# Decoder layer: the last group's second half in two parts of 256 tokens, relu of these parts on VectorE, and a new order of steps

## Chip, cores and metric

The kernel runs on one core of a Trainium2 chip. The metric is the device time in microseconds (us) of one execution. TensorE (PE), VectorE (DVE), ScalarE (ACT) and GpSimd (POOL) each run their own instruction stream in order; SyncE (SP) issues the DMAs. The streams meet only in semaphores.

## What is computed

32 sequences of 64 tokens, model width 128, in float32; 2048 tokens in all. Three sub-layers follow one another, each with a residual sum and a layer norm behind it:

```
x = _layernorm(x + _L0_attn_ref(x, ...))    # S4D long convolution, then gelu
x = _layernorm(x + _L0_xattn_ref(x, ...))   # 8 gated experts: relu(x proj_in) proj_out, weighted by gate
x = _layernorm(x + _L0_ffn_ref(x, ...))     # feed-forward 128 -> 512 -> 128 with a sine term
...
hidden = jnp.einsum('bsd,df->bsf', x, W1) + b1
q = hidden + quantum_phase * (w_imag * jnp.sin(theta + hidden * 0.1)) * 0.1
return jnp.einsum('bsf,fd->bsd', relu(q), W2) + b2
```

## The kernel before

Tokens are worked in 4 groups of 512 (4 tiles of 128 each). After a head of some 36 us (weights, the convolution's spectrum, the first group's norm) comes one long loop over steps u = 0, 1, 2, ... that all engines write out by hand. Block t of the expert stage (64 blocks, 16 per group, one 128-wide slice of an expert for 512 tokens) has its first product at step u = 4t and its second product (`LAG` = 4) at step 4(t+4). For one block PE does three matmuls (high and low halves of weight and data, `three`, L1032), DVE the relu times the gate (`gate_block`, L869), ACT the high half (`high`, L595), POOL the low half (`low`, L477), PE the second three matmuls (L1087). The rings `gated`, `hb_h` and `hb_l` hold 5 blocks, and the three banks `h_ps` let PE be 3 blocks ahead of DVE.

All other work is slipped in between blocks by the table `AT` (L37): it has for each stage the steps at which the stage stands, one entry per group or per feed-forward piece. Every engine goes through the steps in order and at step u issues what is due there, so an entry moves an instruction in its own engine's stream alone; an instruction that stands earlier than what it waits for holds its engine. Stages that are spoken of here:

- `mul_ue` to `mul_vo` (DVE, L788): four multiplications per group with the convolution's spectrum, read and written in SBUF; `inverse` (PE), `gelu` (ACT), `z1`, `stats1`, `var1` (DVE), `rstd1` (POOL) finish the first sub-layer of groups 1 to 3. `mask` (DVE, L762) makes the gates.
- `o_evac` (ACT, L632) copies the expert sum out of PSUM, when the group's last second product is done; `o_turn` (PE) transposes it, `z2`, `stats2`, `var2` (DVE), `rstd2` (POOL, a power: `inv_std`, L466), `norm2` (DVE), `x2_turn` (PE), `x2_high` (ACT), `x2_low` (DVE) are the second norm and the transpose back.
- the feed-forward has 4 pieces of 128 hidden units per group: `f_first` (PE, three matmuls), `f_whole` (ACT, L603: whole turns), `f_frac` (DVE, L886), `f_sine` (ACT, L614), `f_mix` (DVE, L894), `f_relu` (ACT, L621), `f_second` (PE, one float32 matmul, two records, L1119).
- `y_evac` (ACT, L661), `out_turn` (PE), `z3`, `stats3`, `var3` (DVE), `rstd3` (POOL), `norm3` (ACT; the last group half on ACT, half on DVE) and the store (SP) are the third norm.

`PARTS` (L104) lists the pieces of tokens that the second half (from `o_evac` on) is worked in: one per group. The feed-forward's PSUM banks come from `F_BANK` (L204). So the last group goes through a chain of some 29 us behind the last expert product in whole groups of 512 columns. `keep_clock` (L972) issues idle matmuls.

Of the kernel before, what the change touches and what calls it, by code (L numbers as in the profile page):

```python
# [25 lines left out]
def view(ap, dims, shift=0):  # L26
# [39 lines left out]
    "f_sine": (115, 134, 146, 165, 181, 197, 212, 226, 245, 248, 260, 273, 294, 298, 302, 306),
    "f_mix": (126, 135, 154, 170, 188, 202, 216, 233, 247, 260, 263, 285, 296, 300, 304, 308),
    "f_relu": (124, 140, 150, 172, 188, 204, 219, 235, 247, 260, 269, 278, 297, 301, 305, 309),
    "f_second": (134, 150, 166, 182, 198, 215, 232, 246, 268, 271, 277, 289, 299, 303, 307, 313),
    "y_evac": (177, 246, 290, 321),  # L70
    "out_turn": (188, 254, 295, 316),
    "z3": (187, 252, 293, 314),
    "stats3": (191, 263, 302, 318),
    "var3": (199, 268, 308, 323),
    "rstd3": (195, 270, 312, 318),
    "norm3": (212, 279, 311, 341),
    "mask": (5, 9, 17, 25, 37, 41, 45, 49, 53, 57, 62, 65),
    "spread": (1, 9, 17, 25, 33),
    "spread_copy": (1, 9, 17, 25, 33),
    "sum": (1, 33, 53, 74),  # L80
    "rows": (5, 37, 57, 75),
    "consts": (37,),
    "w1_low": (49,),
# [3 lines left out]
def s4d_moe_ffn_decoder(nc, x, x_rev, gate_w, gate_id, s4d_par, w_in, w_out, w1, w2, ffn_par,  # L87
# [24 lines left out]
    with ExitStack() as ctx:  # L112
# [91 lines left out]
        F_BANK = (1, 2) * (FW // 2 - 2) + (1, 2, 4, 1)  # L204
# [22 lines left out]
        REST = {281: 3}  # L227
# [21 lines left out]
            "fin whole frac sine mix relu fout "  # L249
# [53 lines left out]
        FIRST = {stage: G - len(at) for stage, at in AT.items() if len(at) < G and stage not in ("consts", "w1_low")}  # L303
# [74 lines left out]
        def _(pool):  # L378
# [114 lines left out]
            for u in range(LAST + 1):  # L493
# [6 lines left out]
                if u in AT["w1_low"]:  # L500
                    weight_low(2, w1_l, w1_raw, w1_h, range(1))

        @block.scalar
        def _(act):
# [125 lines left out]
            for u in range(LAST + 1):  # L630
# [24 lines left out]
                for m in due("f_relu", u):  # L655
                    f_relu(m)
# [570 lines left out]
```

## Time and profile before

| what | us |
|---|---|
| three runs | 198.78, 200.12, 200.12; median 200.12 |
| the profiled execution | 199.72 |
| its span, first to last instruction | 198.0 |
| PE, DVE, ACT, POOL busy | 170.0, 154.8, 114.1, 130.9 |
| mean granted clock of TensorE | 0.952 |

The span is what the views below divide; 1.72 us of the execution lie around it. Times in the rows count from the start of the span. A matmul's record is longer than the distance to the next one, since matmuls overlap in the array: 128x512 in the low-precision form follow each other at some 0.23 us, and show 0.39. A wait stands in brackets behind an instruction: the engine's idle time before it, and what ended it.

### The profile page before, as it was taken

How to read it: one execution, taken by the hardware profiler on the slowest of the kernel's cores; microseconds unless marked ns; L12 is line 12 of the kernel's file. 1: busy time of each engine (PE TensorE's matmuls, PEld its weight loads, DVE VectorE, ACT ScalarE, POOL GpSimd, SP SyncE). 2: the span in 40 equal slices, each digit the busy share in tenths (PEclk: the TensorE clock that was granted, in tenths of full speed). 3: DMA queues.
4: the chain of work that ended last, by engine and by line, in shares of the span. 5: the costliest groups of instructions: out<-in, count | busy, mean ns of one | idle time of the engine just before them, and what ended most of it. 6: DMA issues, size and time to landing. Idle time of an engine off the chain costs nothing.

```text
span 198.0 us, 2433 instructions
## 1 busy us (share of the span) xinstructions
PE 170.0 (86%) x675; PEld 109.1 (55%) x675; DVE 154.8 (78%) x357; ACT 114.1 (58%) x202; POOL 130.9 (66%) x137
## 2 busy tenths in 40 slices
PE   0696799889999999798999999999998999876720
PEld 0342535456548475564787786777876778443200
DVE  7899797379869989999686689759599868937641
ACT  5659522344543745223986734976755887587731
POOL 7799483887753999973989576867955985300202
PEclk9999757999999999999999999999999999999795
DMA  3993000007503300399993000000001000010011
GB/s 93 337 417 122 2 0 0 2 2 130 85 0 119 96 3 3 84 136 149 247 161 79 0 0 0 3 0 3 0 0 53 5 0 0 0 53 0 2 53 53
DMA packets 5501, 12.33 MB, mean 62 GB/s; under 512 B 472, under 2 KB 600, under 8 KB 5232
## 3 DMA queue, kind: packets, MB, share of 16 engines
q1 hardware_dynamic: 5488, 12.18, 24.6%
q8 instruction: 5, 0.08, 0.2%
q14 instruction: 8, 0.07, 0.1%
HBM read 11.09 MB, written 1.10 MB: 62 GB/s over the span
## 4 chain that ended last, share of the span: by engine, by line
PE 57%; DVE 18%; ACT 11%; issue 8%; POOL 4%; ACTq 0%; POOLq 0%; DVEq 0%
PE bank L1035 12%; PE bank L1039 11%; PE bank L1036 11%; PE bank L995 5%; PE bank L1014 4%; PE bank L1128 3%; DVE scr L883 3%; PE bank L964 3%; PE bank L975 3%; POOL hb_l L483 2%; PE bank L1043 2%; ACT tbuf L534 2%; DVE uv L792 2%; POOL rs L472 2%; DVE tbuf L792 2%
## 5 line engine op out<-in xcount | busy, mean ns | idle before, releaser
L483 POOL TENSOR_TENSOR hb_l<-scr,hb_h 128x512 fp32r<-128x512 f32 x64 | 86.7, 1375 | 23.4 <-ACT hb_h L601 23.1
L601 ACT ACTIVATE hb_h<-scr 128x512 fp32r<-128x512 f32 x64 | 39.5, 626 | 34.0 <-DVE scr L883 33.7
L883 DVE SCALAR_TENSOR_TENSOR scr<-bank,gbuf 128x512 f32<-128x512 f32 x64 | 43.0, 683 | 9.8 <-PE bank L1039 7.9
L1035 PE MATMUL bank<-xt_h,win_h 128*128 128x512 f32 x64 | 29.9, 467 | 1.4 <-DVE scr L883 0.8
L472 POOL TENSOR_TENSOR rs<-ve,nhalf 128x4 f32<-128x4 f32 x11 | 11.4, 1041 | 29.1 <-DVE ve L812 27.9
L1039 PE MATMUL bank<-xt_l,win_h 128*128 128x512 f32 x64 | 25.3, 395 | 0.0
L1035 PE MATMUL bank<-hb_h,wout_h 128*128 128x512 f32 x64 | 25.1, 393 | 0.0
L1036 PE MATMUL bank<-xt_h,win_l 128*128 128x512 f32 x64 | 25.1, 392 | 0.0
L1039 PE MATMUL bank<-hb_l,wout_h 128*128 128x512 f32 x64 | 25.1, 391 | 0.0
L1036 PE MATMUL bank<-hb_h,wout_l 128*128 128x512 f32 x64 | 25.0, 390 | 0.0
L1128 PE MATMUL bank<-acts,w_sb 128*128 128x512 f32 x32 | 17.4, 635 | 3.0 <-ACT acts L627 3.0
L1035 PEld LDWEIGHTS bank<-xt_h,win_h 128*128 128x128 f32 x64 | 12.0, 188 | 13.7 <-DVE scr L883 5.7
L627 ACT ACTIVATE acts<-tbuf,fc 128x512 f32<-128x512 f32 x16 | 11.5, 719 | 10.5 <-DVE tbuf L898 10.4
L898 DVE SCALAR_TENSOR_TENSOR tbuf<-tbuf,consts,bank 128x512 f32<-128x512 f32 x16 | 11.9, 743 | 4.7 <-ACT tbuf L618 4.7
L772 DVE SCALAR_TENSOR_TENSOR gbuf<-gbuf 128x512 f32<-128x512 int32 x16 | 15.3, 960 | 0.3 <-issue 0.3
L1036 PEld LDWEIGHTS bank<-xt_h,win_l 128*128 128x128 f32 x64 | 12.1, 189 | 3.2 <-issue 1.7
L1039 PEld LDWEIGHTS bank<-xt_l,win_h 128*128 128x128 f32 x64 | 12.0, 188 | 3.3 <-DVE xt_l L830 0.4
L1035 PEld LDWEIGHTS bank<-hb_h,wout_h 128*128 128x128 f32 x64 | 12.0, 188 | 3.0 <-ACT scr L636 0.4
L1036 PEld LDWEIGHTS bank<-hb_h,wout_l 128*128 128x128 f32 x64 | 12.0, 188 | 2.7
L1039 PEld LDWEIGHTS bank<-hb_l,wout_h 128*128 128x128 f32 x64 | 12.0, 188 | 2.6
L891 DVE SCALAR_TENSOR_TENSOR tbuf<-bank,scr 128x512 f32<-128x512 f32 x16 | 11.0, 686 | 2.8 <-ACT scr L611 2.8
L618 ACT ACTIVATE tbuf<-tbuf,consts 128x512 f32<-128x512 f32 x16 | 11.4, 714 | 2.4 <-DVE tbuf L891 2.4
(180 smaller groups left out, 294.5 us busy)
## 6 DMA issues: line engine op xcount, KB each, us to landing
gbuf<-gates SPq DMA_DIRECT2D x6, 1024.0 KB, 12.3
xs<-in_x_dram SPq DMA_DIRECT2D x2, 512.0 KB, 5.9
gbuf<-in_w_in_dram SPq DMA_DIRECT2D x1, 1024.0 KB, 9.4
gbuf<-in_w_out_dram SPq DMA_DIRECT2D x1, 1024.0 KB, 12.7
out_dram<-scr SPq DMA_DIRECT2D x4, 256.0 KB, 2.5
gbuf<-in_gate_id_dram SPq DMA_DIRECT2D x1, 512.0 KB, 10.0
gbuf<-in_gate_w_dram SPq DMA_DIRECT2D x1, 512.0 KB, 10.8
scr<-in_w_dram SPq DMA_DIRECT2D x1, 256.0 KB, 11.8
```

The source lines that it names most:

```text
L472: tt(rs[o][:, c], ve[o][:, c], nhalf[:, c], ALU.pow).then_inc(s_power[k], 1)
L483: tt(hb_l[:, n % RING, w], gated[n % RING][:, w], hb_h[:, n % RING, w].bitcast(F32), ALU.subtract) \
L601: av(hb_h[:, n % RING, w], gated[n % RING][:, w], ACT.Copy).then_inc(S["hi"], 1)
L618: av(f_cols(turn, m), f_cols(turn, m), ACT.Sin, bias=sbias[:, f:f + 1], scale=TWO_PI_SAFE) \
L627: av(piece(act_f, m), f_cols(turn, m), ACT.Relu, bias=fc[:, 3 * FB + f:3 * FB + f + 1]) \
L772: stt(mask[n % MR], ids[:, GT * a:GT * (a + 1)], float(e), gws[:, GT * a:GT * (a + 1)], ALU.is_equal, ALU.mult).then_inc(S["mask"], 1)
L883: stt(gated[n % RING][:, w], h_ps[n % HR][:, w], 0.0, gate_g[g % NGB][:, e * GT + a * P:e * GT + b * P], ALU.max, ALU.mult).then_inc(S["ga ...
L898: stt(f_cols(turn, m), f_cols(turn, m), cff[:, f:f + 1], f_ps(m), ALU.mult, ALU.add) \
L1035: mm(dst, wh, vh, start=first, stop=False)
L1036: mm(dst, wl, vh, start=False, stop=False)
L1039: return mm(dst, wh, vl, start=False, stop=last)
L1128: mm(y_cut(p), w2_sb[:, w], piece(act_f, m), start=f == 0, stop=f == FB - 1).then_inc(S["fout"], 1)
```

## The change

The last group is split: its `o_evac` to store run in two parts of 256 tokens (parts 3 and 4 of five), so the feed-forward has 12 pieces of 512 and 8 pieces of 256 columns. The expert blocks stay 512 wide. Part 3 has its feed-forward sum in the bank of before, part 4 in the expert sum's bank. The 8 small pieces go through three banks (1, 2, 4), and their relu goes from ACT to DVE, as an add and a max. The last part's norm is one tile on ACT and one on DVE. All of the table `AT` has new numbers. The three `keep_clock` matmuls stand directly behind the last expert product.

```
-    "o_evac": (74, 135, 199, 265),
+    "o_evac": (62, 138, 201, 268, 272),
-    "rstd2": (87, 146, 205, 298),
+    "rstd2": (73, 148, 209, 314, 351),
...
-    PARTS = tuple((g, 0, TG) for g in range(G))
+    PARTS = ((0, 0, TG), (1, 0, TG), (2, 0, TG), (3, 0, TH), (3, TH, TG))
...
-    FW = FB * len(PARTS)
+    FW = FB * (len(PARTS) - 2)
...
-        F_BANK = (1, 2) * (FW // 2 - 2) + (1, 2, 4, 1)
+        F_BANK = (1, 2) * (FW // 2) + (1, 2, 4, 1, 2, 4, 1, 2)
...
-        REST = {281: 3}
+        REST = (3,)
...
+        RELU_DVE = (12, 13, 14, 15, 16, 17, 18, 19)
+
+        def relus(m, dve):
+            return sum((k in RELU_DVE) == dve for k in range(m + 1))
...
                 for m in due("f_relu", u):
-                    f_relu(m)
+                    if m not in RELU_DVE:
+                        f_relu(m)
...
-                              tiles_of(p) if p < NP - 1 else tiles_of(p)[:TH])
+                              tiles_of(p) if p < NP - 1 else tiles_of(p)[:TH // 2])
...
+            def f_relu(m):
+
+                f = m % FB
+                dve.wait_ge(S["mix"], m + 1)
+                dve.wait_ge(S["fout"], piece_free(AR, m) + 1)
+                ts(piece(act_f, m), f_cols(turn, m), fc[:, 3 * FB + f:3 * FB + f + 1], 0.0, ALU.add, ALU.max) \
+                    .then_inc(S["relud"], 1)
...
                 for m in due("f_mix", u):
                     f_mix(m)
+                for m in due("f_relu", u):
+                    if m in RELU_DVE:
+                        f_relu(m)
...
-                pe.wait_ge(S["relu"], m + 1)
+                pe.wait_ge(S["relud" if m in RELU_DVE else "relu"], relus(m, m in RELU_DVE))
```

Where the table moves instructions, three places. The first is ACT around the expert sum of group 0. Before, `hb_h` is the high half of a block (`high`), `xt_h` the transposed input of group 1, L636 `o_evac`, L554 a row of gates:

```order
L601 ACTIVATE hb_h<-scr 128x512
L554 ACTIVATE scr<-bank 128x512
L589 ACTIVATE xt_h<-bank 128x512
L601 ACTIVATE hb_h<-scr 128x512 x4
L636 ACTIVATE scr<-bank 128x512
L554 ACTIVATE scr<-bank 128x512
L601 ACTIVATE hb_h<-scr 128x512 x3
```

Now, with L607 for L601, L642 for L636, L560 for L554 and L570 a copy of spread gates:

```order
L595 ACTIVATE xt_h<-bank 128x512
L607 ACTIVATE hb_h<-scr 128x512 x3
L560 ACTIVATE scr<-bank 128x512
L570 ACTIVATE gbuf<-bank 128x512
L607 ACTIVATE hb_h<-scr 128x512 x2
L642 ACTIVATE scr<-bank 128x512
L607 ACTIVATE hb_h<-scr 128x512 x3
```

Before, the high halves of blocks 15 to 18 stood in front of `o_evac`; now the last in front of it is block 15, and blocks 16 to 18 stand behind.

The second place is POOL around the power of `rstd2` of group 0. Before, L483 is the low half of a block, L472 the power, L475 the shift that only `rstd1` and `rstd3` have:

```order
L483 TENSOR_TENSOR hb_l<-scr,hb_h 128x512 x9
L472 TENSOR_TENSOR rs<-ve,nhalf 128x4
L483 TENSOR_TENSOR hb_l<-scr,hb_h 128x512
L472 TENSOR_TENSOR rs<-ve,nhalf 128x4
L475 TENSOR_TENSOR shift<-nmean,rs 128x4
```

Now, with L489 for L483, L478 for L472 and L481 for L475:

```order
L489 TENSOR_TENSOR hb_l<-scr,hb_h 128x512 x11
L478 TENSOR_TENSOR rs<-ve,nhalf 128x4
L489 TENSOR_TENSOR hb_l<-scr,hb_h 128x512 x5
L478 TENSOR_TENSOR rs<-ve,nhalf 128x4
L481 TENSOR_TENSOR shift<-nmean,rs 128x4
```

The power of group 0 now stands behind the low half of block 18 instead of block 21.

The third place is DVE in the last group's feed-forward. Before, L891 is `f_frac`, L898 `f_mix`, L933 `x2_low`, L944 `z3`, L797 `stats3` of group 2:

```order
L933 TENSOR_TENSOR x_l<-bank,x_h 128x512
L891 SCALAR_TENSOR_TENSOR tbuf<-bank,scr 128x512
L944 TENSOR_TENSOR scr<-bank,ppow 128x512
L898 SCALAR_TENSOR_TENSOR tbuf<-tbuf,consts,bank 128x512
L891 SCALAR_TENSOR_TENSOR tbuf<-bank,scr 128x512
L898 SCALAR_TENSOR_TENSOR tbuf<-tbuf,consts,bank 128x512
L891 SCALAR_TENSOR_TENSOR tbuf<-bank,scr 128x512
L797 BN_STATS stat<-scr 128x6 x4
```

Now, with L899 for `f_frac`, L914 for `f_mix`, L949 for `x2_low`, L825 for `norm2` and L907 the relu:

```order
L914 SCALAR_TENSOR_TENSOR tbuf<-tbuf,consts,bank 128x512
L949 TENSOR_TENSOR x_l<-bank,x_h 128x256
L825 TENSOR_SCALAR scr<-scr,mv,rs 128x128 x2
L899 SCALAR_TENSOR_TENSOR tbuf<-bank,scr 128x256 x2
L914 SCALAR_TENSOR_TENSOR tbuf<-tbuf,consts,bank 128x256
L949 TENSOR_TENSOR x_l<-bank,x_h 128x256
L914 SCALAR_TENSOR_TENSOR tbuf<-tbuf,consts,bank 128x256
L907 TENSOR_SCALAR acts<-tbuf,fc 128x256
L899 SCALAR_TENSOR_TENSOR tbuf<-bank,scr 128x256
L907 TENSOR_SCALAR acts<-tbuf,fc 128x256
L899 SCALAR_TENSOR_TENSOR tbuf<-bank,scr 128x256
L914 SCALAR_TENSOR_TENSOR tbuf<-tbuf,consts,bank 128x256
```

The second part's norm and low half now stand among the first part's pieces, and the third norm's work of group 2 has moved behind all of them.

## Rows read from the trace of the kernel before

**Rows 1.** Busy time by stretch: us, PE, PEld, DVE, ACT, POOL, PEclk, DMA, GB/s.

```profile
60.00:80.00 20.00, 19.84 (x90) 12.90 (x89) 18.89 (x33) 9.81 (x18) 16.88 (x12) 1.00 0.19 55
...
100.00:120.00 20.00, 20.00 (x88) 15.82 (x88) 15.32 (x39) 12.92 (x23) 15.68 (x15) 1.00 0.27 52
...
175.00:198.00 23.00, 11.46 (x34) 5.16 (x34) 10.86 (x33) 12.68 (x23) 2.41 (x4) 0.81 0.09 35
```

**Rows 2.** Timeline of ACT, group 0's and last group's copies: start, us, what [wait].

```profile
77.53 0.60 ACT L636 ACTIVATE scr<-bank 128x512 f32<-128x512 f32 x1 [0.52 <-PE bank L1039]
...
169.03 0.60 ACT L636 ACTIVATE scr<-bank 128x512 f32<-128x512 f32 x1
...
175.59 0.60 ACT L654 ACTIVATE x_h<-bank 128x512 fp32r<-128x512 f32 x1
```

**Rows 3.** The chain that ended last, its end: start, us, what.

```profile
187.55 1.63 ACT scr L582 x4
189.18 0.58 ACT scr L665
189.81 0.67 PE bank L1043 x4
190.50 0.70 DVE scr L944
191.23 0.89 DVE stat L797 x4
...
192.87 1.01 POOL rs L472
...
194.19 0.49 ACT scr L582
```

**Rows 4.** Timeline of PE, waits in the first half of the loop.

```profile
83.80 1.94 PE L1014 MATMUL bank<-tbuf,gmat 128*64 128x512 f32 x8 [1.47 <-DVE scr L919]
...
90.33 0.63 PE L1043 MATMUL bank<-ident,scr 128*128 128x128 f32 x4 [0.28 <-DVE scr L818]
...
92.59 1.94 PE L1014 MATMUL bank<-uv,gmat 128*64 128x512 f32 x8 [0.24 <-DVE x_l L933]
```

**Rows 5.** Groups by line and form: busy, mean ns of one; idle before.

```profile
L483 POOL TENSOR_TENSOR hb_l<-scr,hb_h 128x512 fp32r<-128x512 f32 x64 | 86.7, 1375 | 23.4 <-ACT hb_h L601 23.1 <-PE bank L1039 0.3
...
L772 DVE SCALAR_TENSOR_TENSOR gbuf<-gbuf 128x512 f32<-128x512 int32 x16 | 15.3, 960 | 0.3 <-issue 0.3
...
L792 DVE TENSOR_TENSOR tbuf<-tbuf,kr 128x512 f32<-128x512 f32 x4 | 4.3, 1071 | 0.0
...
L792 DVE TENSOR_TENSOR uv<-uv,ki 128x512 f32<-128x512 f32 x2 | 1.4, 685 | 0.0
```

**Rows 6.** Timeline of POOL.

```profile
70.51 11.49 POOL L483 TENSOR_TENSOR hb_l<-scr,hb_h 128x512 fp32r<-128x512 f32 x7
```

**Rows 7.** The groups again: forms of 512 and of 256 columns.

```profile
L589 ACT ACTIVATE xt_h<-bank 128x512 fp32r<-128x512 f32 x3 | 1.8, 585 | 0.0
...
L593 ACT ACTIVATE xt_h<-bank 128x256 fp32r<-128x256 f32 x2 | 0.7, 380 | 2.6 <-PE bank L1043 2.6
...
L830 DVE TENSOR_TENSOR xt_l<-bank,xt_h 128x512 fp32r<-128x512 f32 x3 | 2.1, 688 | 3.1 <-ACT xt_h L589 3.1
...
L857 DVE TENSOR_TENSOR xt_l<-bank,xt_h 128x256 fp32r<-128x256 f32 x2 | 0.8, 420 | 1.3 <-ACT xt_h L593 1.3
...
L694 DVE TENSOR_SCALAR scr<-scr 128x512 f32<-128x512 f32 x1 | 0.4, 426 | 0.0
...
L618 ACT ACTIVATE tbuf<-tbuf,consts 128x512 f32<-128x512 f32 x16 | 11.4, 714 | 2.4 <-DVE tbuf L891 2.4
...
L898 DVE SCALAR_TENSOR_TENSOR tbuf<-tbuf,consts,bank 128x512 f32<-128x512 f32 x16 | 11.9, 743 | 4.7 <-ACT tbuf L618 4.7
```

**Rows 8.** Timeline of PE in the last group: second products, transposes.

```profile
183.46 3.26 PE L1128 MATMUL bank<-acts,w_sb 128*128 128x512 f32 x4
```

**Rows 9.** Busy time by stretch again, where the clock is low.

```profile
183.00:184.00 1.00, 1.00 (x3) 0.50 (x2) 0.98 (x6) 1.00 (x3) 0.00 (x0) 0.50 0.00 0
```

More of the change, by code:

```diff
@@ L66 @@
[L66 to L83, printed above, removed]
+    "mul_ue": (22, 70, 87),
+    "mul_uo": (14, 70, 99),
+    "mul_ve": (21, 69, 93),
+    "mul_vo": (18, 75, 87),
+    "inverse": (35, 89, 112),
+    "gelu": (25, 86, 109),
@@ new lines @@
+    "z1": (33, 88, 114),
+    "stats1": (34, 90, 114),
+    "var1": (34, 95, 122),
+    "rstd1": (32, 95, 154),
+    "norm1a": (39, 105, 162),
+    "norm1b": (29, 111, 161),
+    "xt_turn": (49, 121, 175),
+    "xt_high": (41, 113, 176),
+    "xt_low": (50, 117, 177),
+    "o_evac": (62, 138, 201, 268, 272),
+    "o_turn": (78, 145, 209, 272, 274),
+    "z2": (78, 143, 209, 273, 280),
+    "stats2": (79, 147, 212, 274, 280),
+    "var2": (85, 150, 214, 277, 281),
+    "rstd2": (73, 148, 209, 314, 351),
@@ new lines @@
+    "norm2": (87, 153, 217, 280, 291),
+    "x2_turn": (104, 158, 225, 281, 287),
+    "x2_high": (99, 150, 218, 278, 288),
+    "x2_low": (102, 163, 225, 289, 298),
+    "f_first": (110, 119, 140, 154, 167, 175, 207, 222, 228, 232, 253, 255, 284, 286, 292, 292, 297, 313, 318, 325),
+    "f_whole": (102, 119, 139, 147, 160, 175, 205, 217, 226, 233, 253, 253, 280, 287, 296, 297, 298, 305, 318, 324),
+    "f_frac": (112, 134, 159, 159, 174, 194, 214, 223, 238, 240, 257, 265, 295, 295, 300, 302, 303, 312, 321, 325),
@@ new lines @@
+    "out_turn": (193, 254, 299, 334, 463),
+    "z3": (196, 252, 329, 361, 411),
+    "stats3": (223, 263, 353, 404, 487),
+    "var3": (229, 270, 356, 432, 508),
+    "rstd3": (219, 261, 363, 499, 549),
+    "norm3": (250, 275, 393, 522, 582),
+    "mask": (7, 9, 17, 27, 38, 39, 41, 47, 54, 58, 60, 75),
+    "spread": (0, 19, 27, 34, 43),
+    "spread_copy": (4, 10, 16, 27, 54),
+    "sum": (7, 37, 52, 76),
+    "rows": (22, 35, 52, 74),
+    "consts": (29,),
+    "w1_low": (17,),
+    "rest": (268,),
@@ L246, in s4d_moe_ffn_decoder @@
             "oev ot z2 stats2 var2 rstd2 xn2 x2t x2h x2l "
-            "fin whole frac sine mix relu fout "
+            "fin whole frac sine mix relu relud fout "
             "yev yt z3 stats3 var3 rstd3 res resd")
@@ L301, in tiles_in @@
             return range(TG) if k == 0 else tiles_of(p)
-        FIRST = {stage: G - len(at) for stage, at in AT.items() if len(at) < G and stage not in ("consts", "w1_low")}
+        FIRST = {stage: G - len(at) for stage, at in AT.items() if len(at) < G and stage not in ("consts", "w1_low", "rest")}
         FIRST.update({"mask": MR, "spread": 3, "spread_copy": 3})
@@ L499, in _ @@
                     low(t)
-                if u in AT["w1_low"]:
+                for _ in due("w1_low", u):
                     weight_low(2, w1_l, w1_raw, w1_h, range(1))
@@ L906, in _ @@
                     gate_mask(n)
-                if u in AT["consts"]:
+                for _ in due("consts", u):
                     ffn_constants()
```

45 lines of the change are left out of this document (13 added, 32 removed).

## The prediction

> **What bounds the kernel now.** I read the busy times by stretch first, then the chain that ended last, then each engine's timeline with its waits. The reader should see three stretches. From 100 to 120 us PE has no idle time at all [rows 1]: there the order of the other engines' steps can give little, as long as it delays nothing. From 60 to 80 us DVE is at 18.89 of 20 us [rows 1], and soon after PE waits for it at 83.80, 90.33 and 92.59 us [rows 4]; these waits make 1.47 + 0.28 + 0.24 = 1.99 us. The third stretch is the tail. The last group's expert sum is copied from 169.03 us [rows 2], and from there to the span's end at 198.0 us are 28.97 us, in which no engine is full: of the 23 us from 175 us on, ACT is busy 12.68, PE 11.46 and DVE 10.86 [rows 1]. That is a chain of 512-column instructions with one engine at a time.
>
> I cut the tail at four points. A, second norm: from 169.03 us to the end of `x2_high` at 175.59 + 0.60 = 176.19 us [rows 2], 7.16 us. B, feed-forward: to 187.55 us, where ACT goes on to group 2's third norm [rows 3], 11.36 us. C, last output and third norm: to 194.19 us, where ACT begins the last norm [rows 3], 6.64 us. D, last norm and store: 3.81 us.
>
> **The change part by part: the tail.** With halves, each part runs A to D with shorter instructions, one behind the other, so that one part's wait is another's work. The price of a half comes from two pairs: on ACT 0.585 us at 512 columns and 0.380 at 256, on DVE 0.688 and 0.420 [rows 7]. So 256 columns less save 0.205 us on ACT and 0.268 on DVE; `f_mix` becomes 0.743 - 0.268 = 0.475 us, `f_sine` 0.714 - 0.205 = 0.509 [rows 7].
>
> A. On the first half's path the copy saves 0.2 us, `z2` 0.27, `x2_high` 0.2. The steps that go by tile have two instead of four: the statistics, 0.89 us for four [rows 3], save 0.45, and I estimate by them the sums and the norm at 0.7 together and the transposes (0.67 us for four [rows 3]) at 0.15 for each of two. That is 2.1 us off. The power is not shorter in proportion, as its 1.01 us [rows 3] is for 4 columns already. Against it, the order puts second products of 512 columns between PE's transposes, and group 1's third norm (1.63 us for four tiles, as in group 2 [rows 3]) before the last sine of group 2 on ACT, whose mix stands ahead of the first half's low part on DVE. I take 0.5 us for that: A becomes 5.6 us, 1.6 off.
>
> B. Before, a piece goes from ACT to DVE and back, three times on ACT. Now the relu is DVE's and both parts' pieces are mixed, so that DVE is what fills up. Its work per small piece: `f_frac` 0.420, `f_mix` 0.475, and the relu. No row has that relu. Below it is half of the 512-column add from SBUF to SBUF, 0.426 us [rows 7], so 0.21; above it is ACT's 0.714 for a full-width sine [rows 7], or, if POOL were to hold it up, what a multiplication takes beside POOL, 1.071 [rows 5], but POOL has only powers and shifts in the tail. I take 0.33, between half and the whole of the SBUF row that it is nearest to. Eight pieces make 8 x 1.225 = 9.8 us. Into the same stretch go the second half's low part, 0.42, and group 2's `z3`, 0.70 [rows 3]; the first `f_whole` before it (0.585 - 0.205 as a copy) makes the fill, 0.4. That is 11.3 us of durations, of which instructions issued back to back overlap a little; for some 26 of them I estimate 1 us in all. B becomes 10.3 us, 1.1 off. It is the term least sure: DVE goes from half busy to nearly full.
>
> C. The copy, transposes, `z3` and statistics of the last part save 0.2 + 0.2 + 0.27 + 0.45 us, and the sums some 0.2: 1.3 off. Group 2's norm (1.63 us on ACT [rows 3]) no longer stands ahead of the last copy, but its statistics and variance now stand on DVE between the feed-forward and the last part's `z3`, at about the same price; I count that as nothing. What would uncover it is a late relu of piece 17, behind which they queue.
>
> D. One tile on each engine instead of two: ACT's 0.49 us from one to the next [rows 3] saves some 0.4. The store is half as large; I take nothing for it.
>
> The clock. From 183 to 184 us the granted clock was 0.50, that is 1.2 of 2.4 GHz, after PE had waited for the feed-forward, and there four records of second products took 3.26 us [rows 8, 9], 0.81 each for 512 columns. The new tail has short matmuls and more gaps, and the last two second products stand on the path: at the low clock a half-size one takes 0.81 us instead of about 0.4. I add 0.5 us. The tail's sum is -1.6 - 1.1 - 1.3 - 0.4 + 0.5 = -3.9 us.
>
> A rule of the Trainium skill speaks against halves: VectorE: DVE Perf Modes, section "The TRN2 errata — SBUF-src ops pay a fixed extra latency per instruction", says that each instruction pays a fixed latency and advises tiles of at least 512 elements. From its cycle table a half-size read of PSUM would cost some 0.39 us, an estimate from that page; the sum by it would be 0.03 us lower for each such instruction. The rows agree with a fixed part, 2 x 0.420 - 0.688 = 0.15 us per split instruction, and it is in the sum above.
>
> **The loop.** The work is the same, with other neighbours. Twelve multiplications on DVE take 1.071 us where POOL works beside them and 0.685 where it does not [rows 5], and from 70.51 us POOL ran seven low halves without a pause, 11.49 us [rows 6]. The new order puts `o_evac` of group 0 ahead of the high halves of blocks 16 to 18, so ACT waits for the second product of block 15 at step 76 with 14 steps in hand, and POOL runs dry. Just there, at steps 69, 70, 70 and 75, DVE has group 2's four multiplications: 4 x (1.071 - 0.685) = 1.5 us less. The 16 masks at 0.960 [rows 5] may gain too, where ACT's earlier waits starve POOL. On the other side ACT's hold costs second product 16 the copy, a high half and a low half of 1.375 us [rows 5]; PE has a gate sum, a transpose and a first product to put beside that. The gain is bounded by these 1.5 us on top of PE's waits of 1.99 us [rows 4], 3.5 us; the loss by a hold of POOL, below, at 6.5 us. I take -2.0 us, the waits of rows 4, since they lie where the moved multiplications are.
>
> The lock is also a rule of the Trainium skill: SBUF — State Buffer, section "Practical consequences", has a DVE instruction with two SBUF inputs contend with a GpSimd instruction that reads SBUF. The trace agrees, with 1.071 against 0.685 us.
>
> The sum: 199.72 - 3.9 - 2.0 = 193.8 us. The profiled execution, 199.72, lies between the runs shown and 0.4 under their median of 200.12; I give 193.9.
>
> **Rivals.**
> 1. Only the tail pays. The loop's waits move instead of going, since DVE has the same instructions up to the last inverse and must finish them before it. For it: DVE's share of 18.89 of 20 us [rows 1]. Against it: part of that is waiting for POOL. 199.72 - 3.9 = 195.8 us.
> 2. The loop pays all: each wait goes and so do the masks' delays, -3.5 and -3.9: 192.3 us, or 191.3 if the relu takes 0.21 (8 x 0.12 less).
> 3. The tail is given back. DVE is the only engine left with work, its relu takes as long as ACT's 0.7, eight times 0.4 us more (3.2), and the loop gives nothing: 199.72 - 3.9 + 3.2 = 199.0 us. For it: B is a sum of DVE's instructions; against it: the SBUF row of 0.426.
> 4. Slower: POOL is held. `rstd2` of group 0 stands at step 73 now, and waits for `var2` at step 85, with the low halves of blocks 19, 20 and 21 behind it. From the copy of group 0's sum at 77.53 us [rows 2] to the last inverse at 92.59 us [rows 4], steps 76 to 104, a step took 15.06 / 28 = 0.54 us, so a hold of the 12 steps is 6.5 us; if PE reaches second product 19 at step 92 before POOL has made its power and low half (1.01 + 1.375 us [rows 3, 5]), the hold goes to the end. It decides when `var2` comes less than 2.4 us before that. That gives 199.72 - 3.9 + 6.5 = 202.3 us. Against it: seven steps with three blocks and an inverse lie between 85 and 92, 3.8 us at that pace.
>
> **How the numbers follow.** The forecast of 193.9 (192.8 to 195.0) has 0.40; rival 1 0.25; rival 2 0.14; rival 3 0.13; rival 4 0.08. A measurement of this kernel can tell about 1% from no change. Over 1% faster than 200.12 is under 198.1 us: forecast and rivals 1 and 2, and a little of 3, 0.80. Rival 3 is within 1% for the most part, 0.12. Rival 4 is slower, 0.08. The range goes from 190.7, a little under rival 2 with the short relu, to 198.8, near rival 3's value.
>
> **What would show it.** In the changed profile the time from the copy of the last group's first half to the span's end should be some 25 us, DVE nearly without gaps between the first small `f_frac` and the last `z3`, the relu near 0.33 us. Group 2's multiplications should show about 0.69 us each, with POOL idle beside them, and PE should have no wait over 0.5 us before the last inverse. A PE wait for a low half there speaks for rival 4, relu rows of 0.6 us or more for rival 3. A copy of the last group's first half no earlier than 169 us into the span says that the loop gave nothing, and that my second term was wrong.

## The result, and the profile after

| | before | changed |
|---|---|---|
| median us | 199.45 (198.78 to 200.12, 4 runs) | 194.34 (192.58 to 196.29, 4 runs) |
| profiled execution, its span, us | 199.72, 198.0 | 192.71, 190.9 |
| mean granted clock | 0.952 | 0.989 |

The ratio is 0.965, with a 95% interval of 0.959 to 0.970: faster; the median lies near the 193.9 us of the forecast. The changed kernel's runs lie at 192.58 and 192.71 us (mean clock 0.989) and at 195.96 and 196.29 us (0.957 and 0.959), and the ratio is taken from the first pair.

Cut at the first expert product and at the copy of the last group's sum, the two profiled executions compare so:

| stretch, us | before | changed | difference | forecast |
|---|---|---|---|---|
| head, to the first expert product | 36.77 | 34.74 | -2.03 | 0 |
| loop, to the copy | 132.26 | 131.32 | -0.94 | -2.0 |
| tail, to the end of the span | 28.97 | 24.84 | -4.13 | -3.9 |

Tail and loop make -5.07 us, where I forecast -5.9; a stretch for which I forecast nothing, the head, brings this pair to -7.10. The same three numbers were read from each run below.

The tail first. Busy time by stretch (us, PE, PEld, DVE, ACT, POOL, granted clock, DMA share, GB/s) of the changed kernel; the first row answers to [rows 1]:

```profile
60.00:80.00 20.00, 19.00 (x88) 12.49 (x86) 18.70 (x31) 11.00 (x21) 16.42 (x12) 1.00 0.28 61
175.00:180.00 5.00, 4.52 (x25) 3.52 (x26) 4.74 (x15) 3.77 (x10) 0.00 (x0) 1.00 0.01 2
180.00:185.00 5.00, 2.85 (x12) 1.38 (x10) 4.90 (x22) 1.79 (x5) 1.01 (x1) 1.00 0.00 0
185.00:191.00 6.00, 0.00 (x0) 0.00 (x0) 1.66 (x12) 2.83 (x7) 1.96 (x5) 0.62 0.25 87
```

In the loop DVE is as full as before, 18.70 of 20 us. In the tail it fills the feed-forward, 4.74 and 4.90 of 5 us, where before it was at 10.86 of 23, and the clock holds at 1.00 up to 185 us, where before it was at 0.50 from 183 to 184 us [rows 9]. ACT's timeline in the changed tail, with the copies and the norm that answer to [rows 2, 3]:

```profile
166.06 0.66 ACT L642 ACTIVATE scr<-bank 128x256 f32<-128x256 f32 x2 [0.55 <-PE bank L1059]
...
170.47 0.38 ACT L660 ACTIVATE x_h<-bank 128x256 fp32r<-128x256 f32 x1
...
172.09 0.84 ACT L617 ACTIVATE scr<-bank,consts 128x256 int32<-128x256 f32 x2
...
185.28 2.83 ACT L588 ACTIVATE scr<-scr,shift,rs 128x128 f32<-128x128 f32 x7 [1.43 <-POOL shift L481]
```

DVE's timeline there (L899 `f_frac`, L907 the relu, L825 the last norm's tile):

```profile
172.60 0.79 DVE L899 SCALAR_TENSOR_TENSOR tbuf<-bank,scr 128x256 f32<-128x256 f32 x2 [0.47 <-ACT scr L617]
...
181.80 0.61 DVE L907 TENSOR_SCALAR acts<-tbuf,fc 128x256 f32<-128x256 f32 x2
...
187.34 0.35 DVE L825 TENSOR_SCALAR scr<-scr,mv,rs 128x128 f32<-128x128 f32 x1 [0.81 <-POOL rs L478]
```

From 166.06 us to the end of the first `x2_high` at 170.85 (A) are 4.79 us, to the last relu's end at 182.41 (B) 11.56, to the last norm's tile at 187.34 (C) 4.93, and to 190.9 (D) 3.56.

Groups by line and form of the changed kernel (busy time, mean ns of one): the small second products and the new relu:

```profile
L1148 PE MATMUL bank<-acts,w_sb 128*128 128x256 f32 x16 | 4.4, 394 | 0.2 <-DVE acts L907 0.2
...
L907 DVE TENSOR_SCALAR acts<-tbuf,fc 128x256 f32<-128x256 f32 x8 | 2.7, 347 | 0.0
```

The relu takes 0.347 us, near the forecast (0.33). DVE's timeline of the changed kernel, the four multiplications of group 2 (L792 before, [rows 5]):

```profile
70.18 0.68 DVE L799 TENSOR_TENSOR tbuf<-tbuf,ki 128x512 f32<-128x512 f32 x1
70.78 2.38 DVE L799 TENSOR_TENSOR tbuf<-tbuf,kr 128x512 f32<-128x512 f32 x2
...
74.28 1.76 DVE L799 TENSOR_TENSOR tbuf<-tbuf,ki 128x512 f32<-128x512 f32 x1
```

They take 4.82 us, where before they took 1.17 to 1.18 each, 4.70 in all: two are short now, and two are longer than before. All twelve multiplications together went from 12.4 to 13.5 us. PE's waits in the changed loop, which answer to [rows 4]:

```profile
60.97 0.49 PE L1059 MATMUL bank<-hb_l,wout_h 128*128 128x512 f32 x1 [0.48 <-POOL hb_l L489]
...
74.42 1.04 PE L1027 MATMUL bank<-gbuf,pairs 128*32 128x512 f32 x2 [0.52 <-DVE gbuf L779]
...
86.04 0.50 PE L1055 MATMUL bank<-xt_h,win_h 128*128 128x512 f32 x1 [1.02 <-DVE scr L890]
...
88.14 0.50 PE L1055 MATMUL bank<-xt_h,win_h 128*128 128x512 f32 x1 [0.43 <-DVE scr L890]
...
90.85 0.50 PE L1055 MATMUL bank<-xt_h,win_h 128*128 128x512 f32 x1 [0.59 <-DVE scr L890]
```

The 1.99 us of [rows 4] did not go either: here stand 3.04 us. What went are three waits later in the loop of before, and with them the long norms in front of them. PE's timeline before:

```profile
123.58 0.50 PE L1035 MATMUL bank<-xt_h,win_h 128*128 128x512 f32 x1 [0.29 <-DVE scr L883]
...
151.65 0.63 PE L1043 MATMUL bank<-ident,ppow 128*128 128x128 f32 x4 [0.23 <-DVE ppow L818]
152.82 0.50 PE L1035 MATMUL bank<-xt_h,win_h 128*128 128x512 f32 x1 [0.54 <-DVE scr L883]
```

DVE's timeline before, `norm2` of groups 0, 1 and 2, four tiles each:

```profile
89.07 1.11 DVE L818 TENSOR_SCALAR scr<-scr,mv,rs 128x128 f32<-128x128 f32 x4
...
118.32 4.00 DVE L818 TENSOR_SCALAR scr<-scr,mv,rs 128x128 f32<-128x128 f32 x4
...
147.45 4.06 DVE L818 TENSOR_SCALAR ppow<-ppow,mv,rs 128x128 f32<-128x128 f32 x4
```

POOL's timeline before, beside the last of these:

```profile
147.38 3.79 POOL L483 TENSOR_TENSOR hb_l<-scr,hb_h 128x512 fp32r<-128x512 f32 x3
```

DVE's timeline of the changed kernel, the same three norms:

```profile
81.33 4.05 DVE L825 TENSOR_SCALAR scr<-scr,mv,rs 128x128 f32<-128x128 f32 x4 [0.31 <-POOL rs L478]
...
114.39 1.12 DVE L825 TENSOR_SCALAR scr<-scr,mv,rs 128x128 f32<-128x128 f32 x4 [0.53 <-POOL rs L478]
...
144.94 1.12 DVE L825 TENSOR_SCALAR ppow<-ppow,mv,rs 128x128 f32<-128x128 f32 x4
```

The four tiles take 1.11 us by themselves and 4 us beside POOL's low halves. Before, group 0 had the short norm and groups 1 and 2 the long one, with 1.06 us of PE waits right behind; now it is the other way round, and the waits are in front of the last inverse. Over the whole loop PE's waits of 0.15 us or more sum to 3.74 us before (the 1.99, these 1.06 and 0.69 for the first masks, shown in experiments 5 and 6) and to 3.04 us now; these 0.70 us are most of the loop's 0.94.

### The profile page after: what moved, and what is told of

It is laid out like the page before. It is cut to its first block, busy times and chain, and to the rows that moved or that the text cites. A ratio compares the mean times of both kernels' runs of the same rounds, so it can differ in the third digit from the quotient of the medians.

```text
span 190.9 us, 2530 instructions
## 1 busy us (share of the span) xinstructions
PE 165.9 (87%) x695; PEld 109.1 (57%) x695; DVE 157.0 (82%) x378; ACT 113.4 (59%) x210; POOL 133.7 (70%) x140
## 4 chain that ended last, share of the span: by engine, by line
PE 49%; DVE 29%; issue 9%; ACT 6%; POOL 5%; DVEq 0%; POOLq 0%; ACTq 0%
PE bank L1055 14%; PE bank L1059 13%; PE bank L1056 13%; DVE scr L890 4%; PE bank L1148 4%; ACT scr L588 3%; PE bank L1063 3%; DVE tbuf L799 2%; DVE gbuf L757 2%; DVE gbuf L779 2%; DVE kp L760 2%; DVE stat L804 2%; POOL rs L478 2%; PE bank L1027 2%; DVE scr L825 1%
## 5 line engine op out<-in xcount | busy, mean ns | idle before, releaser
L489 POOL TENSOR_TENSOR hb_l<-scr,hb_h 128x512 fp32r<-128x512 f32 x64 | 87.3, 1390 | 21.9 <-ACT hb_h L607 21.8
L890 DVE SCALAR_TENSOR_TENSOR scr<-bank,gbuf 128x512 f32<-128x512 f32 x64 | 43.3, 683 | 12.8 <-PE bank L1059 12.4
L607 ACT ACTIVATE hb_h<-scr 128x512 fp32r<-128x512 f32 x64 | 39.1, 626 | 20.8 <-DVE scr L890 20.7
L478 POOL TENSOR_TENSOR rs<-ve,nhalf 128x4 f32<-128x4 f32 (+1 forms) x13 | 12.2, 942 | 23.2 <-DVE ve L819 23.1
L1148 PE MATMUL bank<-acts,w_sb 128*128 128x512 f32 (+1 forms) x40 | 16.4, 513 | 0.2 <-DVE acts L907 0.2
L624 ACT ACTIVATE tbuf<-tbuf,consts 128x512 f32<-128x512 f32 (+1 forms) x20 | 12.5, 633 | 5.1 <-DVE tbuf L899 4.9
L914 DVE SCALAR_TENSOR_TENSOR tbuf<-tbuf,consts,bank 128x512 f32<-128x512 f32 (+1 forms) x20 | 12.6, 637 | 2.8 <-ACT tbuf L624 2.8
L617 ACT ACTIVATE scr<-bank,consts 128x512 int32<-128x512 f32 (+1 forms) x20 | 11.6, 598 | 4.2 <-PE bank L1059 3.9
L984 PE MATMUL bank<-xs,scr 64*128 64x512 f32 x32 | 11.4, 805 | 1.2 <-ACT tbuf L540 1.2
## 6 DMA issues: line engine op xcount, KB each, us to landing
scr<-in_w_dram SPq DMA_DIRECT2D x1, 256.0 KB, 11.3
```

Source lines behind the costliest of these rows:

```text
L478: tt(rs[o][:, c], ve[o][:, c], nhalf[:, c], ALU.pow).then_inc(s_power[k], 1)
L489: tt(hb_l[:, n % RING, w], gated[n % RING][:, w], hb_h[:, n % RING, w].bitcast(F32), ALU.subtract) \
L607: av(hb_h[:, n % RING, w], gated[n % RING][:, w], ACT.Copy).then_inc(S["hi"], 1)
L617: av(piece(whole, m), f_ps(m), ACT.Identity, bias=tbias[:, f:f + 1], scale=0.1 * INV_TWO_PI) \
L624: av(f_cols(turn, m), f_cols(turn, m), ACT.Sin, bias=sbias[:, f:f + 1], scale=TWO_PI_SAFE) \
L890: stt(gated[n % RING][:, w], h_ps[n % HR][:, w], 0.0, gate_g[g % NGB][:, e * GT + a * P:e * GT + b * P], ALU.max, ALU.mult).then_inc(S["ga ...
```

## Experiments

**1. Before again.** No edit.

> The kernel before, run again to see the span and the granted clock of each of its executions. Open question: the profile of before had a granted clock of 0.50 in a stretch of its head, from about 22 to 32 us, and reached its first expert product at 36.77 us; that of the changed kernel had 1.00 there and reached it at 34.74 us. Theory H (the low clock in the head comes in some executions and not in others, whatever the kernel): some executions here show a mean clock near 0.98 and a span near 196, others 0.95 and a span near 198; the changed kernel then gains only some 3.7 us, like for like. Rival H0 (the head of the kernel before always meets the low clock): all executions here show about 0.95 and a span of 197 to 198.5 us.

Measured: 199.86 us median of 12 runs (198.23 to 200.37), ratio 0.9996 (0.997 to 1.003). Spans go from 196.5 to 198.6 us and clocks from 0.946 to 0.982, so some executions lose less clock than others, as H says. But they are not two kinds, and the span doesn't follow the clock alone: 196.5 us has 0.968, and 0.982 has 197.0 and 197.2. The gain of only 3.7 us that I drew from H did not come out either: with equal heads it is 6.0 us (experiments 5 and 6).

The head by rows, PE's timeline before:

```profile
20.68 1.98 PE L975 MATMUL bank<-win_h 128*128 128x512 f32 x6 [1.65 <-ACT uv L534]
...
24.25 3.62 PE L995 MATMUL bank<-gbuf,scr 64*128 64x512 f32 x4
```

PE's timeline of the changed kernel, the same place of the same code:

```profile
20.98 1.66 PE L995 MATMUL bank<-win_h 128*128 128x512 f32 x6 [1.65 <-ACT uv L540]
...
23.66 1.88 PE L1015 MATMUL bank<-gbuf,scr 64*128 64x512 f32 x4
```

The pause of 1.65 us is the same. Behind it four records of gate spreads take 3.62 us before and 1.88 now, for the granted clock fell to 0.50 (1.2 of 2.4 GHz) before, and stayed at 1.00 now. The stretch before:

```profile
25.00:30.00 5.00, 5.00 (x16) 1.92 (x16) 4.27 (x9) 1.38 (x3) 3.73 (x4) 0.50 0.00 0
```

The same stretch of the changed kernel:

```profile
25.00:30.00 5.00, 4.13 (x21) 1.56 (x20) 4.96 (x10) 2.23 (x5) 4.36 (x4) 1.00 0.00 0
```

What decides between the two in one execution no run shows.

**2. The tail alone.** The changed code, with before's steps for all but the last group's second half:

```
-    "mul_ue": (22, 70, 87),
+    "mul_ue": (13, 68, 86),
...
-    "o_evac": (62, 138, 201, 268, 272),
+    "o_evac": (74, 135, 199, 268, 272),
...
-    "rstd2": (73, 148, 209, 314, 351),
+    "rstd2": (87, 146, 205, 314, 351),
```

> The changed kernel's code and tail (two parts of 256 tokens, relu on VectorE) with the loop steps of the kernel before for everything that isn't the last group's second half. If the tail's gain stands by itself (my theory, -4.13 us between the copy of the last group's sum and the end by the two traces): the copy of the last group's first half is near 132.3 us behind the first expert product, and from it to the end of the span are about 25 us, 0.980 of the time before at an equal clock in the head. If the tail needs the new order of the loop: the tail is over 27 us.

Measured: ratio 0.983 (0.978 to 0.989), loop 132.91 us, tail 25.70. The tail's gain stands mostly by itself, -3.3 of -4.1 us. The loop is 0.6 us longer than I expected; this execution's head ended at 34.59 us, and with so early a head before's order takes 132.86 us in the kernel before too (experiment 5). The other 0.86 us of the tail are, by the trace, an order on ACT: with before's steps group 1's third norm (1.64 us from 172.99 us) stands ahead of the first small piece's whole turns, and the first small `f_frac` comes 7.51 us behind the copy instead of 6.54.

**3. The loop alone.** The reverse: before's code and tail with the changed kernel's steps for the loop.

> The kernel before's code and tail with the changed kernel's steps for the loop. Predicted at first: -2.0 us. By the two traces: the stretch from the first expert product to the copy of the last group's sum is 131.3 us instead of 132.3, so -0.9 us and a ratio of 0.995 at an equal clock in the head; the tail stays at about 29 us. If the loop order gives nothing by itself, the stretch is 132.3 us.

Measured: loop 131.21 us as expected (-1.05), but the tail became 29.86, and the ratio is 0.997 (0.992 to 1.002). The tail of one part gives most of the loop's microsecond back, and the trace shows where. Group 1's third norm (1.65 us from 170.42 us) now stands on ACT ahead of group 2's last sine, and the last group's norm stands on DVE behind the mix that needs this sine: it begins 5.14 us behind the copy, where before it was 4.69, so 0.45 us. The last transposes take 1.07 us at the low clock where they took 0.67 [rows 3], so 0.40 us. The loop's order was not tried with a tail of one part fitted to it.

**4. The norm of group 0 later.** The 4.05 us of the norm suggested a cure:

```
-    "norm2": (87, 153, 217, 280, 291),
+    "norm2": (92, 153, 217, 280, 291),
```

> The changed kernel with one number changed: the second norm of group 0 on VectorE stands at step 92 instead of 87. In the changed kernel it took 4.05 us for four tiles (1.11 us before), beside three low halves that GpSimd had in its queue after waiting for the variance, and TensorE then waited 1.02, 0.43 and 0.59 us. If GpSimd slows it (theory): at 92 the four tiles take 1.1 to 1.8 us, TensorE's waits between 85 and 92 us shrink by 1 us or more, and the time falls by 0.5 to 1.5 us. Rival: the work VectorE has to do until the last inverse is the bound anyway; the norm gets shorter or not, the waits move to the last inverse, and the time stays within 0.3 us. Other rival: the norm at 92 comes too late for the transposes at step 104, and the second half of group 0 starts later, with no effect on the end.

Measured: ratio 0.976 (0.971 to 0.982), and a loop of 132.45 us instead of 131.32, 1.1 us longer. DVE's timeline of this kernel, the norm:

```profile
85.77 2.83 DVE L825 TENSOR_SCALAR scr<-scr,mv,rs 128x128 f32<-128x128 f32 x4
```

PE's timeline there:

```profile
88.75 0.63 PE L1063 MATMUL bank<-ident,scr 128*128 128x128 f32 x4 [1.01 <-DVE scr L825]
90.45 0.50 PE L1055 MATMUL bank<-xt_h,win_h 128*128 128x512 f32 x1 [1.07 <-DVE scr L890]
...
91.48 0.63 PE L1055 MATMUL bank<-hb_h,wout_h 128*128 128x512 f32 x1
```

And the busy time by stretch behind the second wait:

```profile
91.00:93.00 2.00, 2.00 (x6) 1.55 (x5) 2.00 (x4) 1.18 (x3) 2.00 (x3) 0.50 0.98 137
```

The theory's size was wrong: at step 92 POOL still worked through its low halves, and the norm took 2.83 us. The waits moved to the transposes and kept their sum: 2.08 us here, 1.02 + 0.43 + 0.59 = 2.04 in the changed kernel. Behind them the granted clock was 0.50, where a record takes 0.63 us instead of 0.39, and the changed kernel's trace has 1.00 there. The first rival was right on the waits; with their sum unchanged, the low clock is what is left to explain the 1.1 us, though no run parts the two.

**5 and 6. The pause in the head filled**, in both kernels:

```
-            weight_high("wout", wout_h, wout_raw)
             spectrum(3)
+            weight_high("wout", wout_h, wout_raw)
...
-            keep_clock(bank[:, 1, :], 6)
+            keep_clock(bank[:, 1, :], 13)
```

> The kernel before with its head changed so that TensorE's pause of 1.65 us ahead of the idle matmuls (20.68 us) is filled: ScalarE copies the last spectrum before it makes wout's high half, and 13 idle matmuls follow instead of 6. Theory H (the granted clock of 0.50 from 22 to 32 us comes after that pause, in some executions, and has nothing to do with the change under study): the clock stays at 1.00 in the head, the first expert product starts near 34.7 us instead of 36.8, the span is near 196 us and the time near 197.7, in nearly all executions. Rival: the low clock has another cause, and the head and its spread stay as they are; or the idle matmuls delay the kernel's transpose and nothing is won.

> The changed kernel with the same edit of the head. Theory H: nearly all executions show a span near 191 us and a time near 192.7, none near 196; against the kernel before with this head, the change is then worth 5.2 us or so (4.1 in the tail, 0.9 in the loop), like for like. Rival: half of the executions stay near 196 us.

Measured: the changed kernel with this head runs at 192.58 to 192.76 us (clock 0.990 to 0.993), none near 196. That the upper pair of the changed kernel had a low clock in its head fits this, but no such execution of it was profiled. Before with this head: 198.92 us median (198.32 to 199.97, ratio 0.9999), clock 0.962 to 0.982. Its profiled head is as H says, 34.78 us at a clock of 1.00, but the loop takes 132.86 us and gives 0.60 of the 1.99 us back, and the median misses the 197.7 us that I expected. PE's timeline, its first wait in the loop:

```profile
40.70 1.12 PE L995 MATMUL bank<-gbuf,scr 64*128 64x512 f32 x2 [1.32 <-DVE gbuf L772]
```

That gate spread waits 1.32 us for DVE's mask, and before, with its later head, 0.69 us (PE's timeline before):

```profile
42.10 1.12 PE L995 MATMUL bank<-gbuf,scr 64*128 64x512 f32 x2 [0.69 <-DVE gbuf L772]
```

The mask is not ready for an earlier head, and in the changed order PE has no such wait. Where the other executions of this kernel lose clock isn't shown; only one of each kernel has a profile.

With equal heads the change is worth 196.6 - 190.6 = 6.0 us of span, more than the 5.2 that I expected: head -0.18, loop 132.86 to 131.26 = -1.60, tail 28.96 to 24.74 = -4.22. The profile of before with this head is the fastest of its ten runs; by the medians the change is worth 198.92 - 192.62 = 6.3.

**7. The relu of the small pieces back on ACT**, with the filled head:

```
-        RELU_DVE = (12, 13, 14, 15, 16, 17, 18, 19)
+        RELU_DVE = ()
```

> The changed kernel with that head, and the relu of the last group's eight pieces back on ScalarE, as for all other pieces; the steps stay. Theory T1 (VectorE bounds the tail's feed-forward, 20.9 of 27 us busy and 4.7 to 4.9 of 5 in its middle): eight relu of 0.347 us leave VectorE, ScalarE gets eight of some 0.37; the tail gets no shorter by that since the pieces wait for ScalarE (sine, whole turns, relu in one queue), and is 0.5 to 2 us longer, 25.4 to 27 us. Rival T2 (the move of the relu does not matter): the tail stays within 0.3 us of 24.84. Rival T3 (VectorE is the bound and the relu costs there what it takes): the tail is 1 to 2.5 us shorter.

Measured: ratio 0.985 (0.980 to 0.989), 196.51 us, and a tail of 28.84 us: in this order all that the split tail gives is gone, more than T1 allowed. PE's timeline of this kernel at the end:

```profile
185.35 0.66 PE L1063 MATMUL bank<-ident,scr 128*128 128x128 f32 x2 [2.79 <-ACT scr L672]
185.80 1.91 PE L1148 MATMUL bank<-acts,w_sb 128*128 128x256 f32 x4
```

ACT's timeline there, the last relu and the copy:

```profile
184.34 0.51 ACT L633 ACTIVATE acts<-tbuf,fc 128x256 f32<-128x256 f32 x1 [0.55 <-DVE tbuf L914]
184.75 0.45 ACT L672 ACTIVATE scr<-bank,fc 128x256 f32<-128x256 f32 x1
```

The busy time by stretch there:

```profile
185.00:190.00 5.00, 3.05 (x8) 1.78 (x8) 2.57 (x17) 2.21 (x6) 1.27 (x3) 0.50 0.00 0
```

ACT ends its last relu at 184.85 us, 18.89 us behind the first copy; on DVE the last relu ended 16.35 us behind it. Behind it ACT copies the first part's sum, for which PE waited 2.79 us, with the last second products in its queue; these then ran at 0.50.

**8. That copy earlier**, all else as in 7:

```
-    "y_evac": (167, 243, 295, 365, 375),
+    "y_evac": (167, 243, 295, 335, 375),
```

> The kernel with the filled head and the relu of the eight small pieces on ScalarE (head_relu_act, tail 28.84 us), with one number changed: the copy of the first part's feed-forward sum stands on ScalarE at step 335 instead of 365, ahead of the last two relu instead of behind them. In head_relu_act TensorE waited 2.79 us at 185.35 us for that copy, with the last second products queued behind the transposes, and then ran them at a granted clock of 0.50. Theory (of the 4.1 us that the relu's move gave, a part is ScalarE's load and a part is this queue and the clock that it loses): TensorE's wait falls under 1 us, the tail becomes 26 to 27.3 us, still 1.3 us or more over 24.74, since ScalarE has eight relu of some 0.5 us more to do from 172 us on. Rival A (the engine does not matter, only the order): 24.5 to 25.3 us. Rival B (the load of ScalarE is all): 28 to 28.8 us.

Measured: 194.56 us, ratio 0.974 (0.971 to 0.976), and a tail of 26.93 us, in the theory's range; PE's waits there are 0.15 and at most 0.75 us (PE's timeline of this kernel):

```profile
182.60 0.41 PE L1063 MATMUL bank<-ident,scr 128*128 128x128 f32 x2 [0.15 <-ACT scr L672]
...
184.79 0.91 PE L1148 MATMUL bank<-acts,w_sb 128*128 128x256 f32 x2 [0.75 <-ACT acts L633]
```

So of the 4.10 us between 24.74 and 28.84, 1.91 are one copy's place in ACT's queue with the clock that went with it, and 2.19 remain with the relu on ACT in this order. Not all of these are ACT's load. The last two second products and two transposes take 0.91 and 0.69 us, where the pair before takes 0.70 and 0.41, so some 0.5 us are clock (granted 0.52 from 185 to 190 us); and PE's second products, still at the steps chosen for a relu on DVE, wait 1.22 and 0.53 us for ACT's relu at 177.05 and 179.03 us, with first products behind them. No run has the relu on ACT with steps fitted to it, so what ACT's load costs by itself stays open.

**9. The relu on DVE without the split.** Before with the filled head, and only the last group's relu moved:

```
+        RELU_DVE = (12, 13, 14, 15)
...
-                pe.wait_ge(S["relu"], m + 1)
+                pe.wait_ge(S["relud" if m in RELU_DVE else "relu"], relus(m, m in RELU_DVE))
```

> The kernel before (last group in one part of 512 tokens, before's steps) with the filled head, and only the relu of the last group's four pieces on VectorE. With it the four cases stand side by side: whole and relu on ScalarE (28.96 us from the copy to the end), split and relu on ScalarE (28.84), split and relu on VectorE (24.74), and this one. Theory (the two edits need each other: split pieces fill ScalarE's queue, and only with the relu gone from it does the split pay; a whole piece is a chain in which one engine works at a time, so the relu's engine matters little): the relu takes some 0.55 us instead of 0.6, and the tail is 28 to 29 us. Rival (the relu's move alone makes the gain): the tail is 25 to 27 us.

Measured: ratio 1.008 (1.005 to 1.012), tail 30.62 us: slower than the theory, and the rival is out for this order. Its relu takes 0.484 us. Of the loss of 1.66 us, some 1.3 come in the feed-forward, where a relu stands on DVE ahead of what the next piece needs (the first from 178.93 us, with the next piece's `f_frac` behind it at 179.33): the last `f_mix` comes 18.40 us behind the copy instead of 17.10. Some 0.4 us are clock, for the last transposes, 0.67 us in [rows 3], take 1.09 in the chain that ended last:

```profile
189.51 1.09 PE bank L1062 x4
```

The four cases, tail in us:

| | relu on ACT | relu on DVE |
|---|---|---|
| one part of 512 | 28.96 | 30.62 |
| two parts of 256 | 28.84 | 24.74 |

With these steps neither edit pays alone, and together they give 4.2 us. But the steps have a share in that: with one other step the split and the relu on ACT come to 26.93 us (experiment 8), 2.03 us under the kernel before with this head, and the relu on DVE then gives the other 2.19.

**10. One low half fewer beside the norm.** The changed kernel with the filled head, and POOL's power one block later:

```
-    "rstd2": (73, 148, 209, 314, 351),
+    "rstd2": (77, 148, 209, 314, 351),
```

> The changed kernel with that head, and the power of group 0's second norm one block later in GpSimd's queue, behind the low half of block 19 (step 77 instead of 73). In the changed kernel GpSimd waits 1.46 us for the variance at 79.91 us with block 19's low half queued behind, then runs three low halves in one go just while VectorE makes the second norm, four tiles in 4.05 us. Theory: the wait takes block 19's low half in, one low half fewer stands beside the norm, the norm takes about 3 us, TensorE's waits of 1.02 + 0.43 + 0.59 us shrink by some 1 us, and the loop from the first product to the last group's copy is 130.3 instead of 131.3 us. Rival (VectorE's work up to the last inverse is the bound, whatever each instruction takes): the norm is shorter, but the waits move and the loop stays at 131.3 us.

Measured: 191.67 us (191.55 to 191.81; 192.62 without the edit), ratio 0.961 (0.957 to 0.965). The loop is 130.32 us. POOL's timeline of this kernel:

```profile
79.98 1.39 POOL L478 TENSOR_TENSOR rs<-ve,nhalf 128x4 f32<-128x4 f32 x1 [0.20 <-DVE ve L819]
81.34 2.52 POOL L489 TENSOR_TENSOR hb_l<-scr,hb_h 128x512 fp32r<-128x512 f32 x2
```

DVE's timeline, the norm:

```profile
81.41 3.06 DVE L825 TENSOR_SCALAR scr<-scr,mv,rs 128x128 f32<-128x128 f32 x4 [0.31 <-POOL rs L478]
```

PE's timeline, its waits:

```profile
87.22 0.50 PE L1055 MATMUL bank<-xt_h,win_h 128*128 128x512 f32 x1 [0.43 <-DVE scr L890]
...
89.93 0.50 PE L1055 MATMUL bank<-xt_h,win_h 128*128 128x512 f32 x1 [0.59 <-DVE scr L890]
```

The wait of 1.46 us shrinks to 0.20, two low halves stand beside the norm instead of three, the norm takes 3.06 us, and the first of PE's waits, 1.02 us, is gone. That is as the theory said, to 0.1 us.

**11 and 12. Two tries at DVE's share of the tail**, both on top of 10: the relu of group 2's last piece on DVE too (`RELU_DVE` from 11 on, that step from 278 to 292), or one small relu (piece 14) back on ACT.

> The kernel with the filled head and the power at step 77 (head_rstd2, tail 24.72 us, time 191.67), and the relu of group 2's last piece on VectorE too, where VectorE waited 0.47 us before the first small piece while ScalarE was at 4.48 of 5 us (170 to 175 us). Theory: ScalarE gets its whole turns 0.5 to 0.7 us earlier, VectorE the relu in what was a gap, and the tail becomes 24.2 to 24.6 us. Rival: VectorE is the bound from there on, and the relu of 0.6 us delays it: 24.8 to 25.3 us.

> head_rstd2 with one of the eight small relu (piece 14) back on ScalarE, where ScalarE waited 0.53 and 0.43 us between 176 and 180 us while VectorE was at 4.74 and 4.90 of 5 us. Theory (VectorE is the bound in that stretch): one relu of 0.35 us less there, the tail becomes 24.4 to 24.6 us. Rival (the pieces' chain over ScalarE is as long): ScalarE's sines come 0.4 us later and the tail is 24.7 to 25.2 us.

Measured: 191.55 us (191.40 to 191.57) with a tail of 24.75, and 191.83 us with 25.13. The first meets neither range and tells nothing apart: the relu fills the gap of 0.47 us, ACT's whole turns then wait 1.22 us for the first products instead, and the time is that of experiment 10 within what these runs tell. The second refutes the theory, for one relu less on DVE makes the tail 0.4 us longer, as its rival has it: pieces go round over both engines, and busy shares of 95% on DVE do not make it the only bound.

The kernels of experiments 10 to 12 beat both, the changed one with its head filled by 0.8 to 1.1 us.

## Why the prediction was right, and where it was not

- **The tail, -3.9: right, -4.13 (-4.22 with equal heads).** The terms were not as good as their sum, and that they made up for each other is luck. A gave 7.16 - 4.79 = 2.4 us instead of 1.6: the 0.5 us that I charged for second products and group 1's norm in between did not come there. B gave nothing, 11.36 to 11.56, instead of 1.1. DVE's own stretch is as worked out: from the first `f_frac` at 172.60 to 182.41 us 9.8 us, with group 2's `z3` in it at 180.43 (only its statistics stand behind the last relu); I had 11.3 less a fill of 0.4 and 1 us of overlap. But the fill is 1.75 us and not 0.4, because I counted the whole turns alone. The first part's low half, begun at 171.20 us, and its matmuls stand ahead of them, and the low half had to wait for the mix of group 2 for 0.35 us: a part of what I charged to A. C gave 1.7 instead of 1.3, D 0.25 instead of 0.4.
- **The clock, +0.5: did not come.** The small second products took 0.394 us each, at a clock of 1.00 up to 185 us. That such products at the low clock cost about what I priced is shown by experiment 7: four records in 1.91 us at 0.50, where the changed kernel has four in 1.13. Without this term my sum would have been -4.4.
- **The relu, 0.33: 0.347.** But I priced it as a load on DVE only and did not ask what ACT would do with it. Experiments 7 and 8 put that at 4.1 us with the steps of the change and 2.2 with one step moved, about half of what the tail gains. The end of rival 3, the tail given back, is what experiment 7 shows with the relu on ACT; its mechanism, a slow relu on DVE, is not.
- **The loop, -2.0: half right in size, wrong in place.** I said that ACT's early hold would starve POOL beside group 2's multiplications and take away the waits of [rows 4]. The hold came, but POOL had a backlog and stood still for 2.12 us only. ACT's timeline of the changed kernel:

```profile
72.94 0.60 ACT L642 ACTIVATE scr<-bank 128x512 f32<-128x512 f32 x1 [4.31 <-PE bank L1059]
```

POOL's timeline of the changed kernel:

```profile
59.63 12.38 POOL L489 TENSOR_TENSOR hb_l<-scr,hb_h 128x512 fp32r<-128x512 f32 x8 [1.52 <-ACT hb_h L607]
74.14 4.31 POOL L489 TENSOR_TENSOR hb_l<-scr,hb_h 128x512 fp32r<-128x512 f32 x3 [2.12 <-ACT hb_h L607]
```

  POOL's idle stretch, from 72.01 to 74.14 us, met one of group 2's four multiplications, and these took 4.82 us instead of 4.70; the waits were 3.04 us instead of 1.99. What paid were waits that I had not listed: 1.06 us behind the norms of groups 1 and 2, and 0.69 us for the first masks. That the short norms took away the 1.06 us is read from the traces; for group 0 experiment 10 tests it, where a shorter norm came with one wait of PE less. I had looked for the lock between DVE and POOL at instructions with two inputs in SBUF, and not at the norm, which has one. The Trainium skill, SBUF — State Buffer, section "Practical consequences", says that a `tensor_scalar` in a two-port mode takes the shared pair too, and that the side that comes second is blocked for the whole instruction. The traces agree in the times: 1.11 us for four tiles alone, 3.06 beside two low halves, 4.05 beside three; which mode the norm runs in they do not show.
- **Rival 4 (POOL held by `rstd2`): its mechanism was there, its price not.** POOL waited 1.46 us, and PE never for a low half behind it (its one wait for a low half, 0.48 us at 60.97, is earlier); the cost came by the low halves that ran beside the norm, and experiment 10 puts it at 0.94 us.
- **The head: counted at nothing, -2.03 us in the profiled pair.** That is clock, and equal heads take it out. With them tail and loop give 5.8 us; I forecast 5.9. That the median of 194.34 is so near 193.9 is luck: it is the middle between 192.6 and 196.1, and with the head filled it is 192.62.

Of the signs that I named, four held (tail near 25 us, DVE nearly without gaps, the relu near 0.33 us, the copy before 169 us, the last of these by 0.94 us of loop and 2.03 of head), and three failed (multiplications of 0.69 us, no PE wait over 0.5 us, POOL idle beside them).

## What to carry to other kernels

When a chain is split into parts, ask what each engine's queue holds in which order: here the split alone gave nothing with one order of steps and 2.0 us with another, and with the relu moved off the engine that every part passes most often it gave 4.2. So try the edits alone and together, and fit the order before an edit is called useless. The second norm's small instructions on VectorE, with one input, read and written in SBUF, took about 1 us more for each GpSimd low half beside them: move GpSimd's waits so that its backlog doesn't run there. And before two profiles are compared, compare the granted clock by stretch, head included, and make it equal in both if it differs.

## What was not expected of the hardware

- One and the same pause of TensorE, 1.65 us at 20.7 to 21 us, was followed by a granted clock of 0.50 in one execution and 1.00 in another. With the pause filled, all four runs of the changed kernel agreed within 0.2 us.
- In the middle of the loop the granted clock was 0.50 behind TensorE's waits of 1.01 and 1.07 us (experiment 4), and stayed at 1.00 behind 1.02, 0.43 and 0.59 us in the changed kernel.
- On VectorE a half-size relu costs 0.347 us, a whole one 0.484: 2 x 0.347 - 0.484 = 0.21 us per split, more than the 0.15 worked out from PSUM reads, and the split still paid together with the relu's move.
